# Other places for the maxima products in a language-model layer's attention

## The edit

The first maxima product of a pair is planned at 46.1 instead of 42.0 blocks ahead of the pair, with 2.0 instead of 1.92 blocks between products. `maxima` rounds a time up to t0 + 2k + 1.88, so a step of 1.92 lets two products share a place now and then, while a step of 2.0 does not. The tables of a pair are planned at 45.9 instead of 45.0 blocks ahead of it; the second set of tables (`tables_k`) stays.

```diff
     for t in range(PAIRS):
         attend(t, t0 + PAIR * t)
-        at(t0 + PAIR * t - 45.0 if t else -13.75, "tables", t)
+        at(t0 + PAIR * t - 45.9 if t else -13.75, "tables", t)
         at(t0 + PAIR * t - 45.0 if t else -11.0, "tables_k", t)
     for t in range(1, PAIRS):
         project(t, t0 + PAIR * t - 77.5, 5.0)
     for t in range(1, PAIRS):
-        maxima(t, t0 + PAIR * t - 42.0, 1.92)
+        maxima(t, t0 + PAIR * t - 46.1, 2.0)
```

## The program it belongs to

```python
q = _l2norm(q) * q_scale
k = _l2norm(k) * k_scale
sim = jnp.einsum('bhid,bhjd->bhij', q, k) * SCALE
sim = sim + slopes * bias
sim = jnp.where(causal[None, None], -neg, sim)
attn = jax.nn.softmax(sim, axis=-1)
out = jnp.einsum('bhij,bhjd->bhid', attn, v)
...
return out @ Wout
```

## Where the time went without the edit

| what | value |
|---|---|
| time, median of 3 (lowest to highest) | 2541.69 us (2540.38 to 2544.93) |
| span of the profiled execution | 2582.4 us |
| TensorE busy | 2344.5 us (91%) |
| VectorE busy | 1790.1 us (69%) |
| ScalarE busy | 1440.2 us (56%) |
| GpSimd busy | 1545.8 us (60%) |
| mean granted TensorE clock | 0.965 |

### Profiler output for the unedited kernel

The page is one execution under the profiler, slowest core; times in us unless marked ns, Lnnn a source line. Parts: engine busy times, 40 slices in busy tenths (PEclk is TensorE's granted clock), DMA queues, the critical chain, the costliest instruction groups (busy, mean ns, idle before and its releaser), DMA issues. The chain is left out here.

```text
span 2582.4 us, 48025 instructions
## 1 busy us (share of the span) xinstructions
PE 2344.5 (91%) x13545; PEld 1223.4 (47%) x13545; DVE 1790.1 (69%) x4950; ACT 1440.2 (56%) x3108; POOL 1545.8 (60%) x1614
## 2 busy tenths in 40 slices
PE   3689999999989999899999999999999999988797
PEld 2334444444444444444444444444444444467686
DVE  4567776767667778868686868686767787755445
ACT  4555665656555656665556665655656554444351
POOL 6365756666676657575757575756566665633505
PEclk9899999999989999999999999999999999999899
DMA  2000111111121111111111010101010002134543
GB/s 49 19 20 20 36 27 39 26 40 26 28 48 28 26 25 33 23 36 31 34 26 38 15 27 16 26 18 26 17 26 16 19 18 79 44 99 129 155 123 118
DMA packets 155915, 106.57 MB, mean 41 GB/s; under 512 B 63952, under 2 KB 139856, under 8 KB 155664
## 3 DMA queue, kind: packets, MB, share of 16 engines
q1 hardware_dynamic: 147984, 82.53, 12.6%
q0 software_dynamic: 7680, 20.98, 2.7%
HBM read 52.94 MB, written 33.29 MB: 33 GB/s over the span
## 5 line engine op out<-in xcount | busy, mean ns | idle before, releaser
L878 POOL TENSOR_TENSOR acc<-acc,probs 128x512 f32<-128x512 f32 (+4 forms) x929 | 917.0, 987 | 333.5 <-ACT probs L1024 250.1
L1024 ACT ACTIVATE probs<-ps,btab 128x512 f32<-128x512 f32 (+4 forms) x1408 | 761.9, 588 | 623.5 <-PE ps L1595 338.7
L1236 DVE CUSTOM_DVE_ANT_0 ps<-ps,tab_l 128x512 f32<-128x512 f32 (+1 forms) x896 | 568.3, 675 | 342.1 <-PE ps L1567 339.6
L1610 PE MATMUL ps<-probs,arena 128*64 128x512 f32 (+4 forms) x2816 | 638.7, 531 | 0.5 <-DVE otf L1288 0.5
L1594 PE MATMUL ps<-arena 128*128 128x512 f16 (+4 forms) x1408 | 479.6, 342 | 1.9 <-DMA arena<-augs 1.4
L1595 PE MATMUL ps<-arena 128*128 128x512 f16 (+9 forms) x1408 | 474.3, 339 | 0.0
L1594 PEld LDWEIGHTS ps<-arena 128*128 128x128 f16 (+1 forms) x1408 | 136.1, 97 | 517.0 <-issue 331.2
L1567 PE MATMUL ps<-arena 64*128 64x512 f16 (+4 forms) x1408 | 245.5, 343 | 108.3 <-DVE mx L1236 97.5
L1539 PE MATMUL ps<-wqkv,xT 128*128 128x256 f32 (+1 forms) x1088 | 288.6, 389 | 0.0
L1236 DVE CUSTOM_DVE_ANT_0 ps<-ps,tab_r 128x258 f32<-128x258 f32 (+2 forms) x512 | 208.0, 447 | 110.9 <-PE ps L1567 109.3
L859 POOL TENSOR_TENSOR rnorm<-nsq,minus_half 128x8 f32<-128x8 f32 x144 | 234.6, 1629 | 12.0
(11 more groups left out here) (182 smaller groups left out, 3175.1 us busy)
## 6 DMA issues: line engine op xcount, KB each, us to landing
arena<-arena SPq DMA_DIRECT2D x512, 32.0 KB, 1.9
rl<-l_row SPq DMA_DIRECT2D x128, 128.0 KB
x_rows<-arena SPq DMA_DIRECT2D x78, 128.0 KB, 2.2
tqk<-x_rows SPq DMA_DIRECT2D x78, 128.0 KB
y_rows<-arena SPq DMA_DIRECT2D x78, 128.0 KB
wqkv<-in_Wkv SPq DMA_DIRECT2D x32, 128.0 KB
arena<-in_w SPq DMA_DIRECT2D x16, 256.0 KB, 3.5
out<-h SPq DMA_DIRECT2D x8, 512.0 KB
```

Source lines behind the costliest of these rows:

```text
L878: pool.tensor_tensor(a, probs[0:rows, (n - 2) % PB, 0:GW] if first else a, p, ALU.add).then_inc(sum_pool, 1)
L1024: nc.scalar.activation(probs[0:rows, n % PB, 0:w], bank(S0 + n % 2)[0:rows, 0:w], ACT.Exp, bias=btab[0:rows, hh, z:z + 1]).then_inc(exp_do ...
L1236: nc.vector.tensor_tensor_reduce(bank(A0 + hd)[:, 0:w], bank(A0 + hd)[:, 0:w], tab, 1.0, NEG, ALU.add, ALU.max, mx[:, hd, it, c:c + 1]).th ...
L1610: mm(bank(O0 + o % 2)[DH * hd:DH * hd + DH, c0:GW], vt[t % 2][0:rows, jt, hd, :], probs[0:rows, n % PB, 0:GW - c0], start=(jt == 0), stop= ...
```

## Timing with the edit

New time over old: 0.9947, so faster.

Beside runs of the kernel before on the same chips, the changed kernel takes 2529.29 us (median of 8, 2524.95 to 2536.44); the kernel before took 2543.31 us (median of 8, 2535.70 to 2549.33). The ratio is 0.9947, with a 95% interval of 0.9930 to 0.9964: some 14 us less.

What follows compares the result with a forecast made beforehand. The prediction took TensorE to set the pace, busy for about 95% of the attention stage. Its terms, -63 (stalls and clock) + 35 (copies) + 8 (tables) = -20 us, gave 2522 us, range 2488 to 2556 us.

Steps and rivals of the forecast that it cites:

- The stalls at the shared places: TensorE's stalls at the third and 28th product, 1.84 and 1.04 us per pair over 15 pairs: 43 us should go.
- The low clock after the stalls: Longer matmuls after each stall, read as a lower clock worth 1 to 2 us per pair: some 20 us should go.
- The copies of the low-precision halves: Twelfth product, about 3 us earlier, waits up to 2 or 3 us per pair for copied low halves: 35 us added.
- The bias tables: ScalarE makes tables ahead of two exponentials, first maximum needs them sooner: 0 to 1 us stall per pair, 8 us added.
- the sum of -63 (stalls and clock) + 35 (copies) + 8 us (tables): Attention stage: stalls and clock saved, minus waits for copies and tables; -20 us in all, with no division term.
- The other side: Copies waited for 3 us every pair, drawing the lower clock, plus tables' delay: 2560 us; slower by over 0.2%: 0.20.

## Afterwards

### Why the prediction was right, and where its sum was not

The forecast was 2522 us in a range of 2488 to 2556 us, faster with a chance of 0.70; it came to 2529.3 us. The direction and the main cause are right. The size is right in part by luck: a wait of 20.5 us was missing from the sum and the price of the tables was 10 us too low, while the other terms came out 13.6 us better than forecast and two small waits of 12.2 us, which the sum did not hold, went away.

**The main cause.** A maxima product is the matmul whose scores VectorE reads for the row maxima. The change takes away the two places per pair of heads at which two of these products stood one behind the other (the second and third, and the 27th and 28th). There TensorE stood until VectorE had read the bank, some 45 us in all, and the low clock after these stalls (0.50, that is 1.2 of 2.4 GHz) cost nearly as much again. The change also moves the products up to the 27th one place earlier or two, and that gives the greater part back. Both halves were shown by runs. With the stalls filled by matmuls that nothing reads, and no product moved, the kernel took 2508.1 us against 2546.0 us: 37.9 us less (28 to 43 us by the interval) for a clock loss that was 37.6 us smaller. With the changed schedule one place later, so that no shared place is left but the third to the 27th product stand where they stood before the change, it took 2490.7 us against 2544.1 us. The change itself gained only 14 us, so the earlier places cost it some 39 us.

**The stalls at the shared places (forecast: 43 us less).** Right. From 140 to 2100 us TensorE's wait for maxima fell from 81.2 to 36.6 us, by 44.6 us.

**The low clock after the stalls (forecast: some 20 us less).** Right in kind, and a little small: the clock loss in the same stretch (the sum over windows of 2 us of one minus the granted clock, times 2 us) fell from 44.4 to 18.8 us, by 25.6 us. Stretches at the low clock fell from 22, of which 20 followed a stall at a shared place, to 9. The Trainium skill, on the page "TensorE: Matmul & The Clock Gate" (section "HAM oscillation — how this bites in real kernels"), tells of waits after which a matmul kernel starts each tile cold, and takes the cost as the time at the low clock times one minus the ratio of the clocks. This case agrees with that cost: 37.6 us by the clock, 37.9 us by the watch, where the stalls were filled and only the clock behind them changed.

**The copies of the low-precision halves, which a product needs and now wants earlier (forecast: 35 us more).** Right in place, and somewhat large: the wait of maxima products for the copied low halves rose from 6.8 to 35.4 us, by 28.6 us. The 12th product, one place earlier, waits in every pair, mostly for 1.7 to 2.0 us. With the whole schedule one place later the wait is 8.4 us.

**The bias tables, which ScalarE now writes ahead of two exponentials (forecast: 8 us more).** Too low: scores waited for these exponentials for 18.4 us, about 1.1 us in most pairs. Two small waits for other ScalarE results fell from 12.8 to 0.6 us, which brings the balance to 18.4 - 12.2 = 6.2 us, near the forecast by luck. These two do not belong to the tables: with the products as changed and the tables where they had been, they came to 1.7 us. In the time of the kernel the tables' own move has no price that shows: with the tables put back, the changed kernel took 2532.9 us against 2529.3 us, with intervals that overlap, and 18 us of waits came back as waits for maxima.

**The step that failed: the sum of -63 (stalls and clock) + 35 (copies) + 8 us (tables) put at nothing a wait that TensorE would now run into, that for the division.** The values of a new group of blocks (the products of the exponentials with v) need a bank that the division of the group two before it, on VectorE, must read first, and the division sits at the end of a chain of sums, transfers to memory and back, and a reciprocal. In one pair of the changed kernel the sums (L1620) began at 523.78 us and the division (L1288) ended at 538.66 us (537.97 + 0.69), 14.9 us later:

```profile
523.78 1.08 PE L1620 MATMUL ps<-acc,ones 128*64 128x512 f32 x4
...
537.97 0.69 DVE L1288 TENSOR_TENSOR otf<-ps,rl 128x512 f32<-128x512 f32 x1 [1.81 <-DMA rl<-l_row]
...
538.92 1.27 PE L1610 MATMUL ps<-probs,arena 128*64 128x512 f32 x4 [1.68 <-DVE otf L1288]
```

The first group of blocks is the short one: from its predecessor's sums to its own it took 13.5 and 15.0 us in two pairs of the kernel before, with the stall and the low clock inside it, and 12.0 us in the same pairs of the changed kernel. So TensorE now arrives ahead of the division and waits, 21.0 us in all against 0.5 us. In the four kernels in which the 27th and 28th product no longer share a place, that stretch was 12.0 to 12.2 us in every pair but the one where the second sequence begins, and they wait for 11.5 to 23.3 us; in those that leave that place or fill its stall it was 13.4 us or more, and this wait is 0.5 us at most. How long they wait goes with the length of the chain: from the sums to the end of the division it took 14.1 us on average (that one pair left out) with the schedule one place later, where the wait is 11.5 us, and 14.6, 14.8 and 15.0 us in the three earlier schedules, where it is 18.4, 21.0 and 23.3 us. Why the chain itself is longer there was not settled.

With the measured terms the sum is -44.6 - 25.6 + 28.6 + 6.2 + 20.5 = -14.9 us, beside a measured -14.0 us. It is a sum over one execution of each kernel, and agrees better than it has to: for the schedule one place later the same sum is about 8 us larger than the measured gain.

**The other side (2560 us, if the wait for the copies drew the low clock in every pair).** It did not come true. The copies were waited for 22 times from 140 to 2100 us, and the clock fell after three of these waits (1.76, 3.42 and 2.85 us long); one of 3.59 us and many of 1.7 to 2.0 us were followed by no low clock. A part of it did: of the nine low stretches that are left, seven follow waits that the change brought (three for copies, two for the division, two for exponentials), and they hold 13.6 of the 18.8 us of clock loss.

### What to carry to other kernels

Where an engine that sets the pace has short stalls, look at the durations right behind each stall as well as at the stall: here the low clock nearly doubled the price, and TensorE's idle time alone would have said that the change gains nothing (105.1 us before, 116.6 us after, from 140 to 2100 us). A schedule that is made even should keep the lead that its inputs need: here with only the first two products of a pair moved ahead the kernel gained 45 us, and with the first 27 moved ahead 12 us. When a stall is removed beside which a long chain ran on other engines, look for who waits at the end of that chain, because part of the gain can turn up there as a new wait, as 20.5 us did here.

### What the hardware showed that was not expected

Stalls of about 1.04 us, in a stage where TensorE is busy for about 95% of the time, were often followed by a lower clock, with a stretch at 0.50: behind the 28th product in 8 of 14 pairs of the kernel before, and in 12 of 14 with only the first two products moved. One such place in the kernel before:

```profile
666.00:668.00 2.00, 0.92 (x10) 0.49 (x8) 1.57 (x7) 0.77 (x3) 1.40 (x5) 0.87 0.15 19
668.00:670.00 2.00, 2.00 (x9) 0.72 (x8) 1.65 (x6) 0.03 (x1) 0.00 (x0) 0.50 0.27 58
670.00:672.00 2.00, 2.00 (x10) 1.51 (x8) 0.36 (x2) 1.35 (x2) 0.00 (x0) 0.77 0.60 146
```

Longer waits elsewhere often were not. Of the ten waits of 1.7 to 2.0 us for the copies in the changed kernel one was followed by a lower clock, and with the changed places and the tables put back none of the 12 waits of 1.23 to 1.41 us of the second product was. So the length of a stall alone did not decide it here, and what did was not shown. Matmuls that nothing reads, put into a stall, paid for themselves: about 2.7 us of them per pair (1.79 + 0.92 us) took 1.4% off the time of a kernel in which no useful operation had moved.
